# Attention scores from two fp32r parts, two heads at a time in the two row halves of the array

### What is the reference?

```python
h = jnp.concatenate([tok(x, W, b), txt], axis=1)              # (32, 324, 256)
h = h + attn(layernorm(h), Wq, bq, Wk, bk, Wv, bv, Wo, bo)
h = h + ffn(layernorm(h), w_gate, w_up, w_down)               # fp4 quantise-dequantise around each linear

def attn(x, ...):                                              # H = 16 heads of 16 values
    q, k, v = (split_heads(x @ W + b) for W, b in ...)
    att = jnp.einsum('bhqd,bhkd->bhqk', q, k) / sqrt(16)
    att = jnp.where(tril, att, -inf)
    att = softmax(att, axis=-1)
    return merge(jnp.einsum('bhqk,bhkd->bhqd', att, v)) @ Wo + bo
```

### Which lines change?

q and k are split into two fp32r parts instead of three bf16 parts, and three products of parts are stacked: 3 x 16 = 48 rows, or 50 with the two parts of the maximum. Even heads lie in partitions 0 to 63 and odd heads in 64 to 127, so that two heads' products stand in different row halves of the array, issued in turn, each to a PSUM bank of its own. The mask product is cut in the same way. The steps for the third part (`part 1`, `last`, the third `stack`) fall away; the stacks are still 12 transfers an image, of f32 now; the negated maxima go out in 6 transfers for each half of the heads instead of 3. The order of steps is otherwise kept. The raw weights of the start are staged in `probs` instead of in `qst`.

```diff
-NPART = 3
-TERMS = 6
-Q_TERMS = [(0, 1, 2), (3, 4), (5,)]
-K_TERMS = [(0, 3, 5), (1, 4), (2,)]
+NPART = 2
+TERMS = 3
+Q_TERMS = [(0, 1), (2,)]
+K_TERMS = [(0, 2), (1,)]
 ROWS = TERMS * HD
+HALVES = 2
+STRIP = P // HALVES
+PAIRS = H // HALVES
...
-    parts = sb("parts", [P, NPART, 4, T], BF16)
-    qst = [sb(f"qst{i}", [P, H, T], BF16) for i in range(2)]
-    kst = [sb(f"kst{i}", [P, H, T], BF16) for i in range(2)]
+    qk_hi = sb("qk_hi", [P, 4, T], F32R)
+    qk_parts = qk_hi[:].bitcast(F32), qkf[:]
+    qst = [sb(f"qst{i}", [P, PAIRS, T], F32R) for i in range(2)]
+    kst = [sb(f"kst{i}", [P, PAIRS, T], F32R) for i in range(2)]
...
             for term in terms[part]:
-                sp.dma_start(rows[i % 2][term:term + ROWS - TERMS + 1:TERMS, :, :],
-                             parts[:, part, t:t + 2, :]).then_inc(stack_in[i], 16)
+                for a in range(HALVES):
+                    first = a * STRIP + term
+                    sp.dma_start(rows[i % 2][first:first + ROWS - TERMS + 1:TERMS, :, :].bitcast(F32),
+                                 qk_parts[part][:, t + a, :]).then_inc(stack_in[i], 16)
...
             for c, (q0, q1) in enumerate(QUERIES):
-                of = slice(c * NPART * H // 2, (c + 1) * NPART * H // 2)
-                sp.dma_start(qst[i % 2][ROWS:ROWS + NPART, half * H // 2:(half + 1) * H // 2, q0:q1],
-                             negturned[half][of, 0:q1 - q0]).then_inc(negmax_in[i][half], 16)
+                for part in range(NPART):
+                    at = (c * NPART + part) * H // 2
+                    row = ROWS + part
+                    sp.dma_start(qst[i % 2][row:row + STRIP + 1:STRIP, half * PAIRS // 2:(half + 1) * PAIRS // 2,
+                                            q0:q1].bitcast(F32),
+                                 negturned[half][at:at + H // 2, 0:q1 - q0]).then_inc(negmax_in[i][half], 16)
...
-            for a in range(2):
-                if mask_first:
-                    mask(a)
-                for x in range(per):
-                    h = h0_ + a * per + x
-                    ins = pe.matmul(to[0:rows, a, x * w:(x + 1) * w], qst[i % 2][0:ROWS, h, q0:w],
-                                    kst[i % 2][0:ROWS, h, 0:w], start=x == 0 and not mask_first,
-                                    stop=x == per - 1 and mask_first, skip_group_check=True)
-                if not mask_first:
-                    ins = mask(a)
-            return ins
+            def mask():
+                for k0 in range(0, rows, STRIP):
+                    keys = min(STRIP, rows - k0)
+                    for a in range(HALVES):
+                        of = slice(a * STRIP, (a + 1) * STRIP)
+                        ins = pe.matmul(
+                            to[0:rows, a, 0:per * w].rearrange("p (h w) -> p h w", w=w)[:, :, q0 + k0:q0 + k0 + keys],
+                            mask_qk[of, k0 // STRIP + 1 - a, 0:rows],
+                            identb[of, a * STRIP:a * STRIP + keys].unsqueeze(1).to_broadcast([STRIP, per, keys]),
+                            start=mask_first and k0 == 0, stop=not mask_first and k0 + keys == rows,
+                            skip_group_check=True)
+                return ins
+
+            if mask_first:
+                mask()
+            for x in range(per):
+                for a in range(HALVES):
+                    of, h = slice(a * STRIP, a * STRIP + ROWS), h0_ // HALVES + x
+                    ins = pe.matmul(to[0:rows, a, x * w:(x + 1) * w], qst[i % 2][of, h, q0:w], kst[i % 2][of, h, 0:w],
+                                    start=x == 0 and not mask_first, stop=x == per - 1 and mask_first,
+                                    skip_group_check=True)
+            return ins if mask_first else mask()
...
-            for a in range(banks):
-                for x in range(per):
-                    h = 4 * q + h0_ + a * per + x
-                    ins = pe.matmul(to[0:rows, a, x * w:(x + 1) * w], kst[i % 2][0:ROWS + NPART, h, slice(*KEYS[kc])],
-                                    qst[i % 2][0:ROWS + NPART, h, KEYS[kc][0]:T], start=x == 0, stop=x == per - 1,
+            for x in range(per):
+                for a in range(HALVES):
+                    of, h = slice(a * STRIP, a * STRIP + ROWS + NPART), (4 * q + h0_) // HALVES + x
+                    ins = pe.matmul(to[0:rows, a, x * w:(x + 1) * w], kst[i % 2][of, h, slice(*KEYS[kc])],
+                                    qst[i % 2][of, h, KEYS[kc][0]:T], start=x == 0, stop=x == per - 1,
                                     skip_group_check=True)
```

More of the change, by code:

```diff
@@ L109, in queries_from, with prob_lo, place_of @@
     return T - KEYS[kc][0]
-def prob_lo(kc, head):
-    return 4 * sum(queries_from(i) for i in range(kc)) + head * queries_from(kc)
+def prob_lo(kc, at):
+    return 4 * sum(queries_from(i) for i in range(kc)) + at * queries_from(kc)
+def place_of(kc, head):
+    nh = next(nh for c, _, nh in EXP_PARTS if c == kc)
+    return head // nh * nh + head % HALVES * (nh // HALVES) + head % nh // HALVES
 def maxima_of(half):
@@ L307 @@
     ("xnT", 0, 1), ("xnT", 0, 0), ("split", 2), ("qk", 0, 3), ("qk", 0, 2), ("qk", 0, 1), ("w sq", 0), ("qk", 0, 0),
[1 row of a table removed]
[1 row of a table added]
     ("v", 1, 2), ("xn", 2), ("wturn", 0), ("wturn", 1), ("w sq", 1), ("qk", 1, 3), ("v", 1, 1), ("qk", 1, 1),
[2 rows of a table removed]
-    ("qk", 2, 0), ("part 1", 2, 1), ("exp", 0, 0, 2), ("exp", 0, 1, 0), ("wturn", 4), ("exp", 0, 0, 1),
-    ("part 1", 2, 0), ("w sq", 3), ("neg", 0, 1), ("exp", 0, 1, 2), ("exp", 0, 1, 3), ("exp", 0, 1, 1),
[2 rows of a table added]
+    ("qk", 2, 0), ("exp", 0, 0, 2), ("exp", 0, 1, 0), ("wturn", 4), ("exp", 0, 0, 1),
+    ("w sq", 3), ("neg", 0, 1), ("exp", 0, 1, 2), ("exp", 0, 1, 3), ("exp", 0, 1, 1),
     ("exp", 0, 0, 0), ("exp", 0, 0, 3), ("wturn", 5), ("attend", 0, 1), ("exp", 0, 3, 1), ("exp", 0, 3, 0), ("w sq", 4),
@@ L318 @@
     ("exp", 1, 0, 3), ("exp", 1, 0, 0), ("turnback", 0, 0), ("turnback", 0, 1), ("neg", 1, 1), ("w sq", 6),
-    ("exp", 1, 1, 1), ("qk", 3, 3), ("qk", 3, 2), ("qk", 3, 1), ("qk", 3, 0), ("part 1", 3, 1), ("attend", 1, 0),
-    ("exp", 1, 1, 3), ("exp", 1, 1, 0), ("part 1", 3, 0), ("exp", 1, 2, 1), ("attend", 1, 1), ("exp", 1, 2, 3),
+    ("exp", 1, 1, 1), ("qk", 3, 3), ("qk", 3, 2), ("qk", 3, 1), ("qk", 3, 0), ("attend", 1, 0),
+    ("exp", 1, 1, 3), ("exp", 1, 1, 0), ("exp", 1, 2, 1), ("attend", 1, 1), ("exp", 1, 2, 3),
     ("exp", 1, 3, 0), ("exp", 1, 3, 2), ("exp", 1, 3, 3), ("neg", 2, 0), ("exp", 1, 3, 1), ("exp", 1, 2, 2),
@@ L353 @@
     ("exp", 1, 1, 2), ("exp", 1, 0, 3), ("w y", 6), ("exp", 1, 0, 0), ("exp", 1, 1, 1), ("w out", 6), ("rest", 3, 1),
-    ("rest", 3, 0), ("exp", 1, 1, 3), ("exp", 1, 1, 0), ("last", 3, 1), ("exp", 1, 2, 1), ("last", 3, 0), ("neg", 2, 0),
+    ("rest", 3, 0), ("exp", 1, 1, 3), ("exp", 1, 1, 0), ("exp", 1, 2, 1), ("neg", 2, 0),
     ("exp", 1, 3, 0), ("exp", 1, 2, 3), ("exp", 1, 3, 2), ("exp", 1, 3, 3), ("exp", 1, 3, 1), ("x2 root", 0),
@@ L371 @@
     ("wo in",), ("text in", 3), ("stack", 0, 0, 2), ("stack", 0, 0, 0), ("stack", 0, 1, 2), ("stack", 0, 1, 0),
[L372 to L377, removed]
+    ("w in", 2), ("stack", 1, 0, 0), ("stack", 1, 0, 2), ("stack", 1, 1, 2),
+    ("stack", 1, 1, 0), ("w in", 3), ("neg out", 0, 0), ("w in", 4),
+    ("neg out", 0, 1), ("w in", 5), ("stack", 2, 0, 2), ("w in", 6), ("neg out", 1, 0),
+    ("stack", 2, 0, 0), ("stack", 2, 1, 2), ("stack", 2, 1, 0), ("neg out", 1, 1), ("w in", 7),
+    ("neg out", 2, 0), ("stack", 3, 1, 0), ("stack", 3, 0, 2), ("stack", 3, 0, 0), ("h1 store", 0),
+    ("stack", 3, 1, 2), ("res in", 1), ("res in", 0), ("neg out", 2, 1), ("x2 store", 0),
     ("h1 store", 1), ("xq in", 1), ("xq in", 0), ("neg out", 3, 0), ("x2 store", 1), ("xq in", 2), ("xq in", 3),
@@ L420, in program @@
     identb = sb("identb", [P, P], BF16)
-    mask_qk = sb("mask_qk", [P, P], BF16)
+    mask_qk = sb("mask_qk", [P, HALVES + 1, P], BF16)
     minus_half, eps = sb("minus_half", [P, NC]), sb("eps", [P, NC])
@@ L482, in program @@
     hq = [hq_even, qkf[:].rearrange("p t n -> p (t n)")[:, 0:FP]]
-    parts = sb("parts", [P, NPART, 4, T], BF16)
-    qst = [sb(f"qst{i}", [P, H, T], BF16) for i in range(2)]
-    kst = [sb(f"kst{i}", [P, H, T], BF16) for i in range(2)]
+    qk_hi = sb("qk_hi", [P, 4, T], F32R)
+    qk_parts = qk_hi[:].bitcast(F32), qkf[:]
+    qst = [sb(f"qst{i}", [P, PAIRS, T], F32R) for i in range(2)]
+    kst = [sb(f"kst{i}", [P, PAIRS, T], F32R) for i in range(2)]
     vblk = [sb(f"vblk{i}", [P, NC, H * VS + VW - VS]) for i in range(2)]
     NM = H // 2 * NC
-    maxima, maxrest = ([sb(f"{a}{i}", [P, NC, H // 2]) for i in range(2)] for a in ("maxima", "maxrest"))
-    maxparts = [sb(f"maxparts{i}", [P, NC, NPART, H // 2], BF16) for i in range(2)]
-    negturned = [sb(f"negturned{i}", [NPART * NM, P], BF16) for i in range(2)]
+    maxima = [sb(f"maxima{i}", [P, NC, H // 2]) for i in range(2)]
```

(81 more changed lines are left out.)

22 lines of the change are left out of this document (8 added, 14 removed), and 8 rows, old and new, of tables (ACT_ORDER, POOL_ORDER).

### What does the profiler show before the change?

One profiled execution on the slowest core, in us unless ns is written; L12 is line 12 of the kernel. 1 busy time (PEld: TensorE's weight loads), 2 busy tenths in 40 slices (PEclk: granted clock), 3 DMA queues, 4 the chain that ended last, 5 costly groups with the idle time before them and its releaser, 6 DMA issues.

```text
span 242.1 us, 5787 instructions; the slowest of 8 cores (240.1 to 242.1 us)
## 1 busy us (share of the span) xinstructions
PE 224.8 (93%) x1965; PEld 189.6 (78%) x1965; DVE 195.0 (81%) x387; ACT 161.0 (67%) x319; POOL 176.8 (73%) x246
## 2 busy tenths in 40 slices
PE   4999999797999999999999999999998998999994
PEld 4899999576676779686886688777787987997974
DVE  0557968989999858889899878597898899687992
ACT  2628786656674857978939786999955563466640
POOL 8681999889989776796937454799977658678710
PEclk9999999979589999999999999999999999999999
DMA  6997084345011256004843012010041010201002
GB/s 151 279 275 245 18 230 132 91 131 156 6 45 43 59 159 164 7 0 113 259 134 110 3 58 67 4 58 21 25 120 35 5 41 5 87 0 37 0 0 89
DMA packets 16887, 20.95 MB, mean 87 GB/s; under 512 B 2588, under 2 KB 14812, under 8 KB 16860
## 3 DMA queue, kind: packets, MB, share of 16 engines
q1 hardware_dynamic: 16860, 20.60, 29.3%
HBM read 9.19 MB, written 3.32 MB: 52 GB/s over the span
## 4 chain that ended last, share of the span: by engine, by line
PE 38%; DVE 20%; POOL 11%; ACT 10%; DMA 8%; issue 8%; SPq 4%; DVEq 0%; ACTq 0%; POOLq 0%
PE psum L1338 6%; PE psum L1321 5%; PE psum L91 4%; DVE maxima L996 4%; PE psum L93 4%; PE psum L92 4%; PE psum L1420 4%; PE psum L1311 3%; DMA qst<-in_w_tok 3%; DMA region<-in_xT 3%; POOL h L636 3%; PE psum L1503 3%; DVE m_amax L919 3%; ACT probs L1225 2%; DVE region L1107 2%
## 5 line engine op out<-in xcount | busy, mean ns | idle before, releaser
L996 DVE TENSOR_REDUCE maxima<-psum 128x2 f32<-128x648 f32 (+2 forms) x56 | 46.0, 847 | 4.2 <-PE psum L1321 2.8
L1225 ACT ACTIVATE probs<-psum 128x648 f32<-128x648 f32 (+2 forms) x64 | 39.4, 659 | 11.5 <-PE psum L1338 10.9
L872 POOL TENSOR_SCALAR_AFFINE_SELECT probs<-probs 128x256 f32<-128x256 f32 (+2 forms) x64 | 31.6, 512 | 10.5 <-ACT probs L1225 10.4
L1321 PE MATMUL psum<-kst,qst 96*128 96x196 bf16 (+2 forms) x192 | 31.7, 265 | 3.3 <-DVE maxima L996 3.0
L91 PE MATMUL psum<-gate_up,rounded 128*128 128x512 f32 (+3 forms) x90 | 33.2, 369 | 0.9 <-DVE rounded L86 0.7
L93 PE MATMUL psum<-gate_up,rounded 128*128 128x512 f32 (+3 forms) x90 | 31.5, 349 | 0.0
L92 PE MATMUL psum<-gate_up,rounded 128*128 128x512 f32 (+3 forms) x90 | 31.4, 349 | 0.0
L1144 ACT ACTIVATE rounded<-psum 128x384 fp32r<-128x384 f32 (+2 forms) x49 | 21.2, 451 | 15.0 <-PE psum L1300 14.9
L1311 PE MATMUL psum<-mask_qk,identb 128*128 128x128 bf16 (+2 forms) x112 | 28.1, 261 | 1.5 <-DVE maxima L996 1.0
L91 PE MATMUL psum<-rounded 128*128 128x256 f32 (+2 forms) x82 | 25.7, 314 | 0.5 <-DVE rounded L82 0.5
L1338 PE MATMUL psum<-qst,kst 99*128 99x196 bf16 (+2 forms) x192 | 24.9, 256 | 0.9 <-ACT probs L1225 0.4
(11 more groups left out here) (143 smaller groups left out, 594.8 us busy)
## 6 DMA issues: line engine op xcount, KB each, us to landing
kst<-parts SPq DMA_DIRECT2D x24, 162.0 KB, 2.9
qst<-parts SPq DMA_DIRECT2D x24, 162.0 KB, 2.9
region<-in_xT SPq DMA_DIRECT2D x4, 588.0 KB, 7.4
region<-in_w_mlp SPq DMA_DIRECT2D x5, 256.0 KB, 3.2
region<-h_dram SPq DMA_DIRECT2D x7, 128.0 KB, 2.0
region<-xq_dram SPq DMA_DIRECT2D x7, 128.0 KB, 2.0
out_rows<-region SPq DMA_DIRECT2D x7, 128.0 KB, 1.7
qst<-in_w_tok SPq DMA_DIRECT2D x2, 384.0 KB, 6.9
```

Of the source, the lines that this page charges most:

```text
L872: pool.affine_select(out=at, in_=at, compare_op=ALU.is_ge, fill=0.0, base=0, pattern=[[0, nh], [1, rows]], channel_multiplier=-1).then_inc ...
L996: dve.tensor_reduce(maxima[half][0:rows, c, at:at + nh].rearrange("p (a h) -> p a h", a=2), src, AX.X, ALU.max).then_inc(max_done.sem, 1)
L1225: act.activation(dst, pair(step)[0:rows, 0:banks, 0:nh // banks * w], ACT.Exp, scale=SCALE).then_inc(exp_done.sem, 1)
L1321: ins = pe.matmul(to[0:rows, a, x * w:(x + 1) * w], qst[i % 2][0:ROWS, h, q0:w], kst[i % 2][0:ROWS, h, 0:w], start=x == 0 and not mask_fir ...
```

### What were the times without the change?

| stretch, us | PE busy | PEld busy | DVE busy | ACT busy | POOL busy | PE clock |
|---|---|---|---|---|---|---|
| 40 to 60 | 16.88 | 14.29 | 18.18 | 12.62 | 17.91 | 0.91 |
| 60 to 80 | 18.84 | 13.67 | 19.03 | 13.12 | 17.24 | 0.83 |
| 80 to 100 | 19.18 | 15.78 | 15.19 | 15.06 | 14.21 | 1.00 |
| 100 to 120 | 19.88 | 15.20 | 18.02 | 17.67 | 16.82 | 1.00 |
| 120 to 140 | 19.59 | 14.78 | 18.73 | 13.40 | 10.29 | 1.00 |
| 140 to 160 | 19.51 | 16.48 | 14.94 | 17.33 | 13.71 | 1.00 |
| 160 to 180 | 19.47 | 15.39 | 16.56 | 17.63 | 18.32 | 1.00 |
| whole span | 224.8 | 189.6 | 195.0 | 161.0 | 176.8 | |

### What was predicted before the run?

The prediction took TensorE to bound, with VectorE close behind. TensorE's work growing 5 to 9 us and about 2 us of waits, partly falling into stretches that wait for VectorE, put 4 us on the end: 248 us, range 238 to 254.

### Faster or slower?

The changed kernel takes 264.75 us (264.43 to 265.13) against 244.16 us before: ratio 1.084, 95% interval 1.080 to 1.087. It is 20.6 us slower. In some executions the cores of one die run at a lower clock whatever the kernel; ratios are taken from executions without that.

A forecast was written before the change was run, and what follows sets the result against it.

The forecast's parts named there:

- slower as the likelier side: Whole kernel: a time above the one before was given chance 0.55, against faster 0.33 and within half a per cent 0.12.
- The prediction's sum: From first maxima (42 us) to last exponentials (171 us): TensorE's score time plus new waits, with 4 us on the end.
- The wide products: 324-column score products on TensorE: two heads side by side in row halves, falling to about half, 8.6 us off.
- Narrow fp32r products: Score products of 196 and 68 columns: a rate near plain f32 held likelier, 18 us more.
- The slow bound: Plain f32 attend products, 1.9 ns a column, taken as the bound above for fp32r score products of 196 and 68 columns.
- TensorE's work grows by about 5 to 9 us: TensorE's score products: 18 us more for narrow ones against 8.6 off for wide ones.
- The masks: Mask products on TensorE: 224 half-height products in pairs instead of 112, about even.
- The new waits: Negated maxima: six transfers for each half instead of three, one issue 0.76 us, about 2 us more waited for.
- The way to the other side: Narrow fp32r score products keep the wide rate, TensorE loses 15 us, VectorE then bounds, about 238 us; faster 0.33.

### Why was the prediction wrong?

The prediction was 248 us, in a range of 238 to 254, with slower as the likelier side; the kernel went from 244.2 to 264.75 us. The side was right, by luck as shown below, and the size far off.

**Main cause.** TensorE ran for much longer at the half clock (1.2 instead of 2.4 GHz). Averaged over the cores, 18.3 us of matmul time were lost to it after the change and 1.5 us before, while the work itself, counted at full clock, fell from 221.5 to 216.8 us and idle time between products rose from 11.2 to 17.6 us. Together that is 18.5 us more. The clock fell mostly because the score products now fill 48 or 50 of the 128 rows instead of 96 or 99. Letting the score products of the changed kernel contract over all 128 rows, with the same columns, order and transfers, brought the clock loss down to 6.5 us. Cutting the contraction of the unchanged kernel from 96 or 99 rows to 72 raised it from 1.5 to 10.0 us, with idle time unchanged (11.2 and 10.8 us), and took the time from 244.1 to 251.2 us. With 48 rows there the loss was 29.4 us. By contrast, halving the bytes of the slowest transfers, which took 3 us of idle time away, left it at 19.9 us, and bf16 operands in place of f32 left it at 14.0. What the rows change most is how long the clock stays down. Up to 200 us of the span the eight cores together had 5 stretches at the half clock before the change, none over 7 us, and 30 after it, the longest of 20.5 us. In the changed kernel they mostly begin behind waits. But waits are not needed: in the unchanged kernel with 48 rows the clock fell 20 us after the last idle time of TensorE. This is the changed kernel's TensorE at the first stretch of its slowest core, after idle times of 1.37 and 0.53 us:

```profile
45.74 0.23 PE L1311 MATMUL psum<-identb,mask_qk 64*128 64x64 bf16 x4 [0.53 <-ACT qk_hi L1202]
...
46.36 0.28 PE L94 MATMUL psum<-rounded 128*128 128x256 f32 x1
46.48 0.35 PE L95 MATMUL psum<-rounded 128*128 128x256 f32 x1
46.62 0.41 PE L93 MATMUL psum<-rounded 128*128 128x256 f32 x1
46.84 0.41 PE L94 MATMUL psum<-rounded 128*128 128x256 f32 x1
```

The distance between two products of 256 columns goes from 0.12 to 0.21 us at 46.6 us. In slices of 4 us the clock then stands at 0.50 until 60 us, with TensorE busy 3.8 to 4.0 us of each. Before the change a longer gap (1.71 us, at 44 to 48 us) was followed by one slice of 0.60. The prediction's sum had no term for a lower clock: it took the clock of before for granted. This is the step that failed by most, 16.8 us.

**The wide products were to fall to half, 8.6 us off. They fell by 0.7 us.** This step failed. The halves do overlap: two products start 3 to 4 ns apart. The Trainium skill, page TensorE: Matmul & The Clock Gate, Part 3 on packing small matmuls, says that products in different row groups run concurrently with starts about 4 ns apart; the trace agrees. But the sum priced a pair of fp32r products by what one wide fp32r product cost elsewhere. A pair of 324 columns took 233 ns to the next pair, and 149 ns when only the operands were read as bf16; before the change two bf16 products in turn took 282 ns. A weight load of 128 columns took 188 ns in f32 and 95 ns in bf16 (medians). The same page, section on weight-path performance modes, says that the fast weight load does not serve fp32, which fits these loads. On top of this come changes of height. On the unchanged kernel with 48 rows each cost 0.1 us (59 to 162 ns into a product, 141 to 240 ns out of it). The changed kernel makes 44 such changes each way on each core, 36 to 38 of them with no idle time between, and products outside the scores and masks cost 2.4 us more. The Trainium skill, page TensorEngine Tiling (Array Packing), section Key Properties, says that a change of tiling mode drains TensorE; the 0.1 us per change agrees with that.

**Narrow fp32r products were feared at the rate of plain f32, 18 us more. They cost 2.2 us less.** The products of 196 columns went from 11.5 to 9.5 us and those of 68 from 4.8 to 4.6. The slow bound came from the f32 products of the attention with v, and nothing in the rows tied fp32r to it. A pair of 68 columns takes 62 to 82 ns, about what two bf16 ones took in turn (64 ns). So "TensorE's work grows by about 5 to 9 us" was wrong in sign: it fell by 4.7 us. Slower, the right side, was forecast for a growth that did not come; the slowdown came from the clock and the waits. That is luck.

**The masks were called about even.** They fell from 10.5 to 6.3 us: four half-height bf16 masks of 128 columns took 0.10 us in the changed trace, where two full ones of 256 columns took 0.22 us. For these bf16 products the overlap halved the cost.

**The new waits were put at 2 us, all for the maxima.** Idle time rose by 6.4 us. TensorE now waits for transfers of both kinds:

```profile
PE psum L1338 <- DMA qst<-negturned: 2.7, 3, 1.4
PE psum L1311 <- DMA kst<-qkf: 2.4, 1, 2.4
PE psum L1324 <- DMA qst<-qkf: 1.8, 2, 1.4
```

The columns are total wait, times and longest, in us. Before, one wait of 0.2 us for a transfer of maxima was all. The extra transfers of the negated maxima were in the sum. The slower stacks of q and k were not: twelve transfers of 162 KB an image looked the same before and after, but their landing went from 2.9 to 4.5 and up to 6.1 us, as each lands within one half of the partitions. The unchanged kernel with its rows packed 3 partitions apart instead of 6 landed them after 4.5 us too and took 250.2 us instead of 245.3. Its transfers into partitions 0 to 47, inside one half, landed 1.14 us apart; those into 48 to 95, over both halves, 0.73 us apart, as before. With half the bytes the changed kernel gained 2.5 us, and its idle time fell from 17.6 to 14.5 us. By the Trainium skill, page SBUF - State Buffer, section on the DMA port swizzle, bandwidth depends on how many of 16 ports the partitions reach, and each half reaches eight of them; these distances agree.

**The way to the other side** was that narrow fp32r products keep the wide rate, TensorE loses 15 us and the time is 238 us. They did not keep it: at 0.12 us for 256 columns a pair of 196 would take 92 ns, and it took 195. TensorE's work fell by 4.7 us, and the clock took back more than that.

**What stays open.** The shares of the clock loss do not add up exactly: the run at full height still lost 6.5 us where the kernel before lost 1.5. Waits of that run (11.9 us idle) and the half-height masks both remain in it. By what measure the clock follows the rows is not shown. The runs with 128, 72 and 48 rows also divided the exponent's scale by 1000, which makes the probabilities nearly alike; no run changed that alone. It is not the cause by itself, as with the same scale the loss fell in the changed kernel, and rose from 10.0 to 29.4 us between 72 and 48 rows in the unchanged one. It is not settled either why fp32r score products at full height cost more (26.1 us for 128 of 324 columns, 0.20 us each) than the fp32r products of q and k at the same 324 columns (0.15 us). The 51 changes of height each way beside its masks can be a part.

### What carries over to other kernels?

A kernel bound by TensorE has a clock term beside its work term. Compute both from starts and granted clock, for a change that takes rows from the array above all: half as many rows on the same columns can cost more clock than the overlap returns. Price two products in row halves by a pair with the same operand type, weight load and neighbours, and count the changes of height. For transfers that scatter rows over partitions, look at where they land as well as at their bytes.

### What did the runs show of the hardware that was not expected?

- Fewer contraction rows cost clock at unchanged product times: from 96 or 99 rows to 72, the loss went from 1.5 to 10.0 us and the time from 244.1 to 251.2 us.
- A change between full and half height cost 0.1 us each way. The unchanged kernel with 48 rows, with 138 changes each way beside its full-height masks, took 1.19 times as long: 17.8 us more work and 27.9 us more lost to the clock.
- In that run the clock fell although TensorE had been busy without a break for 20 us.
- Two fp32r products side by side in the row halves cost about what two bf16 products cost in turn: 233 against 282 ns at 324 columns, 195 against 168 ns at 196, 62 to 82 against 64 ns at 68. With bf16 operands in the halves the first two were 149 and 93 to 100 ns.
- Transfers of the same bytes into 16 rows landed 1.14 us behind one another when all rows lay in partitions 0 to 47, and 0.73 us when they lay in 48 to 95, both with rows 3 partitions apart.
